# Relative-position terms of one head of each pair added by an identity matmul on TensorE

### Which function is being tuned?

```python
dist = jnp.clip(arange(s)[:, None] - arange(s)[None, :], -128, 128) + 128
rel_pos = rel_emb[dist]
scores = einsum('bhqd,bhkd->bhqk', q, k) + einsum('bhqd,qkd->bhqk', q, rel_pos)
attn = softmax(scores / sqrt(8), axis=-1)
local_ctx = einsum('bhqk,bhkd->bhqd', attn, v)
...
```

### What was edited?

For the head with e = 1, the matmul against the near keys becomes the last of its unit, and a further matmul, in fp32, with the 128 x 128 identity as weights and `rel` as moving data, accumulates the relative terms in the same PSUM columns. VectorE adds only for e = 0, and ScalarE waits for the e = 1 units on TensorE's semaphore.

```diff
 def adds_until(a):
-    return sum(1 for x in range(a + 1) if near_tiles(x // 4, x % 2))
+    return sum(1 for x in range(a + 1) if (x // 2) % 2 == 0 and near_tiles(x // 4, x % 2))
...
-                for v, lo, hi in ((1, 0, near[0]), (0, *near), (2, near[1], S)):
+                for v, lo, hi in ((1, 0, near[0]), (2, near[1], S), (0, *near)):
...
+                if e == 1 and near_tiles(J, c):
+                    first, count = near_tiles(J, c)
+                    D_ = first - J + 1
+                    mm = pe.matmul(ps[:, unit % 3, (first - 4 * c) * P:(first - 4 * c + count) * P], ident[:],
+                                   rel[:, J, D_:D_ + count, :, 2 * p + e].rearrange("p d i -> p (d i)"), start=False,
+                                   stop=True, skip_group_check=True)
                 mm.then_inc(qk_done, 1)
...
-                            if near_tiles(J, c):
+                            if e == 0 and near_tiles(J, c):
                                 act.wait_ge(rel_added, GP * ADDS * g + ADDS * p + adds_until(a) + 1)
...
             def add_rel(g, p, a):
-                J, e, c = a // 4, (a // 2) % 2, a % 2
+                J, e, c = a // 4, 0, a % 2
...
                             reduce_tile(g, tiles[0])
-                            add_rel(g, p, 4 * J + 2)
-                            add_rel(g, p, 4 * J + 3)
```

More of the change, by code:

```diff
@@ L655, in _ @@
                         for a in range(UNITS0):
-                            J, c = a // 4, a % 2
+                            J, e, c = a // 4, (a // 2) % 2, a % 2
                             unit = UNITS0 * p + a
-                            if near_tiles(J, c):
+                            if e == 0 and near_tiles(J, c):
                                 act.wait_ge(rel_added, GP * ADDS * g + ADDS * p + adds_until(a) + 1)
```

### What did one profiled run look like?

How to read it: one execution, slowest core, us unless ns; L and a number is a source line. 1 busy time by engine, 2 the same in 40 slices (tenths; PEclk the granted TensorE clock), 3 DMA queues, 4 the chain that set the end, 5 groups by cost and what they waited for, 6 DMA issues and landing times. The chain is left out here.

```text
span 4041.2 us, 71890 instructions
## 1 busy us (share of the span) xinstructions
PE 3229.5 (80%) x23909; PEld 1685.1 (42%) x23909; DVE 2296.0 (57%) x3463; ACT 2100.1 (52%) x3805; POOL 1069.5 (26%) x967
## 2 busy tenths in 40 slices
PE   2578788724960499997399999999999999999997
PEld 1213223111330133332166556556556655655654
DVE  6677677755232477776655545555554554555553
ACT  1355555511210166665166666666666666666664
POOL 0000000001420211111255435434444533543541
PEclk6576666756985599999699999999999999999998
DMA  5222212222428111111311111111111111111111
GB/s 187 68 48 52 63 36 52 48 57 51 107 53 44 24 24 24 28 27 42 100 42 49 32 45 50 31 47 39 46 43 38 49 32 45 53 32 44 39 39 38
DMA packets 192098, 198.89 MB, mean 49 GB/s; under 512 B 114369, under 2 KB 121145, under 8 KB 186970
## 3 DMA queue, kind: packets, MB, share of 16 engines
q1 hardware_dynamic: 154396, 192.23, 18.7%
q10 hardware_dynamic: 37344, 1.97, 1.0%
HBM read 98.98 MB, written 28.81 MB: 32 GB/s over the span
## 5 line engine op out<-in xcount | busy, mean ns | idle before, releaser
L2376 POOL TENSOR_TENSOR tr_t<-tr_t 128x512 f32<-128x512 f32 x384 | 489.0, 1273 | 707.3 <-DVE tr_t L2220 707.3
L2383 POOL TENSOR_TENSOR tr_nq<-tr_t,tr_rn 128x512 f32<-128x512 f32 x384 | 392.6, 1044 | 401.7 <-ACT tr_rn L2116 401.7
L1595 DVE TENSOR_REDUCE attn_mp<-attn_ps 128x1 f32<-128x512 f32 (+3 forms) x660 | 395.5, 657 | 161.8 <-PE attn_ps L1446 86.5
L2081 ACT ACTIVATE tr_pr<-tr_ps 128x768 f32<-128x768 f32 x264 | 213.9, 810 | 385.0 <-PE tr_ps L1903 383.9
L2219 DVE TENSOR_TENSOR tr_t<-tr_ps,tr_tab 128x512 f32<-128x512 f32 x384 | 263.6, 686 | 243.2 <-ACT tr_sq L2090 243.2
L678 DVE TENSOR_REDUCE attn_mcol<-attn_ps 128x1 f32<-128x1024 f32 x274 | 333.2, 1222 | 116.3 <-PE attn_ps L526 115.4
L1918 PE MATMUL tr_ps<-tr_w,tr_xs 128*128 128x512 f32 x768 | 371.2, 605 | 29.1 <-DVE tr_xs L2247 24.7
L2229 DVE TENSOR_TENSOR tr_o<-tr_ps,tr_rd 128x384 f32<-128x384 f32 (+1 forms) x264 | 144.1, 546 | 438.9 <-ACT tr_rd L2106 438.0
L1557 ACT ACTIVATE attn_pr<-attn_ps 128x768 f32<-128x768 f32 (+2 forms) x352 | 300.9, 870 | 166.8 <-PE attn_ps L1479 163.8
L663 ACT ACTIVATE attn_pr<-attn_ps 128x512 f32<-128x512 f32 x512 | 279.6, 597 | 206.9 <-DVE attn_ps L692 200.1
L1903 PE MATMUL tr_ps<-tr_qT,tr_kT 64*128 64x96 f32 (+1 forms) x4224 | 300.8, 282 | 0.0
(11 more groups left out here) (259 smaller groups left out, 5185.1 us busy)
## 6 DMA issues: line engine op xcount, KB each, us to landing
tr_v<-tr_va SPq DMA_DIRECT2D x144, 192.0 KB, 2.5
attn_ka<-scratch_kp SPq DMA_DIRECT2D x72, 288.0 KB, 6.1
tr_v<-tr_va SPq DMA_DIRECT2D x144, 128.0 KB, 2.5
moe_cb<-scratch_combineT SPq DMA_DIRECT2D x32, 512.0 KB
tr_w<-in_w_half SPq DMA_DIRECT2D x12, 1024.0 KB
tr_v<-tr_va SPq DMA_DIRECT2D x48, 256.0 KB, 2.4
scratch_kp<-proj_parts SPq DMA_DIRECT2D x36, 256.0 KB
attn_qg<-scratch_qp SPq DMA_DIRECT2D x10, 784.0 KB
```

What stands on the lines that cost most here:

```text
L1595: dve.tensor_reduce(dst, src, AX.X, ALU.max).then_inc(maxed, 1)
L2376: pool.tensor_tensor(t12[:, slot, i, 0, :], t12[:, slot, i, 0, :], t12[:, slot, i, 1, :], ALU.add).then_inc(summed, 1)
L2383: pool.tensor_tensor(nq[:, slot, i, :].rearrange("p (h e) -> p h e", e=DH), t12[:, slot, i, 0, :].rearrange("p (h e) -> p h e", e=DH), rn[ ...
```

### How fast was the old version?

| | |
|---|---|
| time, median of 3 | 4047.76 us (4047.39 to 4051.94) |
| the profiled execution | 4043.93 us, span 4041.2 us |
| mean granted TensorE clock | 0.87 of full |
| busy share of the span: PE, DVE, ACT | 80%, 57%, 52% |
| 204 to 214 us (pairs): PE, DVE, ACT busy, clock | 7.14, 8.67, 5.99 us of 10, 1.00 |
| 284 to 294 us (pairs): the same | 9.50, 7.53, 5.42 us of 10, 0.50 |
| 324 to 334 us (windows): the same | 8.93, 7.63, 6.02 us of 10, 0.50 |

### What was expected?

In the first attention's pair loop VectorE was taken to set the step at full clock, TensorE at half. A mean step falling from 3.65 to 3.4 us gave 128 x 0.25 = 32 us, so 4,016 us, range 3,972 to 4,070.

### What happened to the run time?

Slower: a run takes 0.77% more time than it did.

The kernel became slower: 4077.89 us (median of 4 runs, 4077.2 to 4085.09) against 4048.94 us, a ratio of 1.0077 (95% interval 1.0061 to 1.0093; the two medians alone give 1.0071). The profiled span is 4075.7 us at a mean granted clock of 0.902 (0.870 before).

A forecast was written before the change was run, and what follows sets the result against it.

The forecast's parts named there:

- the price of the identity product: First attention's pair loop: 0.97 us for 512 columns; 352 on average add 0.67 us a step at full clock, 1.2 at half.
- VectorE is relieved: Pair loop: VectorE loses one add of about 0.85 us a step, falling from 3.2 to about 2.4 us at full clock.
- direct gain: Pair loop, full clock: relief less the added product saves only 0.1 us a step over 128 steps, 13 us.
- TensorE becomes the limit: Pair loop, full clock: TensorE's busy time rises from 2.3 to about 3.0 us, setting a step of 3.1 to 3.2 us.
- The clock rises: Pair loop: TensorE without gaps holds full clock longer, nine steps of ten; the larger term, within 128 x 0.25 = 32 us.
- The mean step before: Pair loop before the change: about 3.65 us a step, some 117 us for 32; 3.4 us forecast after.
- The rival named for a slower end: Pair loop: clock falls as often as now, a third of steps at 5.4 us, mean 3.9, about 4,080 us; slower: chance 0.28.

### Why was the prediction wrong?

**The main cause.** The identity product reads one head of the relative terms, fp32 elements 32 bytes apart, and at full clock TensorE takes 1.55 us for 384 such columns. When it reads as many adjacent elements (so adds other terms, with the same work) it takes 0.84 us, and the kernel with that alone changed takes 4019.7 us instead of 4077.89 (the kernel before took 4050.8 and 4048.94 us beside them): 58 us, twice the 29 us by which the change is slower. With adjacent elements the kernel is 31 us faster than before the change. No run stores the relative terms so that the right ones lie adjacent; what that would cost ScalarE's copies in the windows stays open.

**The step that failed: the price of the identity product, "0.97 us for 512 columns, an estimated 0.67 us a step at full clock".** It was taken from fp32 products of the mixture of experts, whose moving data lies adjacent in memory; the access pattern of the new product was not compared with it. For 384 columns this rate gives 0.73 us; measured were 1.55 us, and 0.84 us with adjacent elements. A full-clock step of 3.1 to 3.2 us was forecast. A step with a product of 384 columns takes 3.95 us, and 3.23 with adjacent elements; the mean of all steps that ran wholly at full clock is 3.88 us, and 3.36 with adjacent elements.

**VectorE is relieved: right, and worth more than the forecast said.** It loses half of its adds, those of one head of each pair. With the terms of that head added by nobody the kernel took 3969.97 us, so the relief is worth some 81 us (against 4050.8 us for the kernel before in those runs). The direct gain had been put at 13 us, with the product netted against the relief. As differences of these times, relief is -81 us, the identity product on adjacent elements +50, elements 32 bytes apart +58. They add up to 27 us by construction, the distance from 4050.8 to 4077.89 us.

**TensorE becomes the limit: right.** In a 10 us window of the loop it is busy 9.85 us, and between 200 and 260 us it waits 0.8 us for ScalarE's exponentials, where it waited 10.0 before. ScalarE's idle time goes mostly to the new product (141.1 of 237.6 us).

**The clock rises: right.** The mean granted clock over this attention went from 0.68 to 0.86, and it is 1.00 in most of the pair loop; in the window where TensorE stood still for 2.73 us it is 0.83. The Trainium skill ("TensorE: Matmul & The Clock Gate", "Part 1: The HAM clock gate") has the clock follow how busy the engine has been recently, and the trace agrees. But this product gets almost nothing from it, 1.65 us at half clock and 1.55 at full.

Of 124 steps (the intervals between successive value products, without the three that hold windows) 46 ran wholly at full clock before the change, 111 after it and 104 with adjacent elements. A full-clock step took 3.27 us on the mean before, so even with adjacent elements, at 3.36 us, it is no shorter: the forecast's direct gain of 0.1 us a step is not there. The 31 us that the kernel gains with adjacent elements thus point to the clock; no run holds the clock fixed to measure that share.

**The mean step before: too small.** It was put at 3.65 us. 622.6 us less three stretches of windows (40.3, 42.1 and 40.3 us) leaves 500 us for 128 steps, 3.91. By the same count a step with adjacent elements takes 3.73 us, where 3.4 was forecast (3.42 before rounding). Both were too small by a similar amount, and the forecast used their difference, 0.25 us against 0.18 measured. That its 4,016 us lie so near the 4019.7 us of the run with adjacent elements is therefore in part luck.

**The rival named for a slower end had nearly the measured time, 4,080 us, and the wrong reason:** it had the clock falling as often as before, and the clock rose from 0.68 to 0.86.

### What carries over to other kernels?

Before moving an add to TensorE as an identity product, look at how far apart the moving elements lie: here a price per column from a product with adjacent elements gave 0.73 us where elements 32 bytes apart took 1.55. VectorE's price for the old add of the same data, 849 ns, did not show it. And where TensorE has become the limit, the clock pays back only what follows the clock.

### What did the runs show of the hardware?

The moving fp32 data of a matmul was read at nearly the same pace with 4 and 8 bytes between elements and, at full clock, at about half of it with 16 and 32: a product of 384 columns took 0.84, 0.87, 1.54 and 1.55 us. The Trainium skill ("Advanced Engine Details and Errata", "SBUF Cachelines") says that SBUF has lines of 16 bytes and that at least two hits on a line are needed to hide the latency of the memory. The trace agrees: two elements 8 bytes apart share 16 bytes, two elements 16 bytes apart don't, and going from 16 to 32 bytes adds nothing. At half clock the penalty is nearly absent (1.58 us with adjacent elements against 1.65 with 32 bytes, for 384 columns).
